# The first half of the turned context is issued from ScalarE's queue

**Profile.** The page is one execution under the profiler, slowest core; times in us unless marked ns, Lnnn a source line. Parts: engine busy times, 40 slices in busy tenths (PEclk is TensorE's granted clock), DMA queues, the critical chain, the costliest instruction groups (busy, mean ns, idle before and its releaser), DMA issues.

```text
span 159.0 us, 2899 instructions; the slowest of 8 cores (155.7 to 159.0 us)
## 1 busy us (share of the span) xinstructions
PE 150.2 (94%) x1049; PEld 120.5 (76%) x1049; DVE 106.5 (67%) x286; ACT 87.2 (55%) x158; POOL 32.5 (20%) x34
## 2 busy tenths in 40 slices
PE   7859999999999989999999999999999999899993
PEld 6844356677877978989866887888889977578992
DVE  1339565886669967747978699897538946755641
ACT  3005443359997966379684293946287512262630
POOL 2600314120129991000010100000000001115910
PEclk9995999999999999999999999999999999999999
DMA  4889999999999600057992029999999763000000
GB/s 97 201 297 292 266 220 351 314 304 335 312 292 289 267 10 0 4 150 262 272 325 86 0 66 332 293 232 323 329 362 391 246 167 106 6 0 0 0 0 33
DMA packets 9715, 31.13 MB, mean 196 GB/s; under 512 B 1499, under 2 KB 3558, under 8 KB 8166
## 3 DMA queue, kind: packets, MB, share of 16 engines
q1 hardware_dynamic: 9558, 30.96, 62.2%
q10 hardware_dynamic: 144, 0.00, 0.0%
HBM read 30.82 MB, written 0.13 MB: 195 GB/s over the span
## 4 chain that ended last, share of the span: by engine, by line
PE 69%; DVE 10%; DMA 10%; ACT 4%; issue 3%; SPq 2%; POOL 0%; DVEq 0%; ACTq 0%
PE ps L697 19%; PE ps L728 14%; DMA cn<-ctx_n 10%; PE ps L568 6%; PE ps L707 4%; PE ps L617 3%; PE ps L834 3%; PE ps L722 2%; PE ps L817 2%; PE ps L790 2%; PE ps L580 2%; PE ps L552 2%; PE ps L844 1%; PE ps L545 1%; DVE low_ring L1341 1%
## 5 line engine op out<-in xcount | busy, mean ns | idle before, releaser
L942 ACT ACTIVATE high_ring<-up_ring 128x1024 fp32r<-128x1024 f32 (+3 forms) x30 | 27.8, 976 | 7.2 <-DMA up_ring<-w_in 7.2
L728 PE MATMUL ps<-down_ring,ht 128*128 128x256 f32 (+2 forms) x116 | 27.8, 380 | 0.0
L1341 DVE TENSOR_TENSOR low_ring<-up_ring,high_ring 128x1024 fp32r<-128x1024 f32 (+2 forms) x24 | 26.2, 1129 | 0.0
L697 PE MATMUL ps<-high_ring,xt_h 128*128 128x512 f32 (+3 forms) x60 | 23.8, 399 | 0.0
L501 POOL TENSOR_TENSOR rstd<-var_eps,mhalf 128x1 f32<-128x1 f32 x8 | 4.7, 591 | 91.0 <-DVE var_eps L1194 80.7
L728 PEld LDWEIGHTS ps<-down_ring,ht 128*128 128x128 f32 (+2 forms) x116 | 20.7, 190 | 2.4 <-issue 0.3
L697 PE MATMUL ps<-low_ring,xt_h 128*128 128x512 f32 (+3 forms) x60 | 22.2, 372 | 0.0
L1039 ACT ACTIVATE s_act<-ps,rstd 128x512 f32<-128x512 f32 (+5 forms) x18 | 10.8, 602 | 13.0 <-PE ps L697 10.0
L697 PE MATMUL ps<-high_ring,xt_l 128*128 128x512 f32 (+3 forms) x60 | 17.4, 372 | 0.0
L519 POOL TENSOR_TENSOR low_ring<-up_ring,high_ring 128x1024 fp32r<-128x1024 f32 (+1 forms) x6 | 12.6, 2144 | 3.7 <-issue 3.7
L617 PE MATMUL ps<-kv_w,ct 128*128 128x512 f32 (+1 forms) x32 | 13.1, 546 | 0.0
(11 more groups left out here) (224 smaller groups left out, 250.6 us busy)
## 6 DMA issues: line engine op xcount, KB each, us to landing
up_ring<-w_in SPq DMA_DIRECT2D x11, 1024.0 KB, 9.6
down_ring<-w_in SPq DMA_DIRECT2D x12, 512.0 KB, 11.1
down_ring<-w_in SPq DMA_DIRECT2D x4, 384.0 KB, 10.6
up_ring<-w_in SPq DMA_DIRECT2D x2, 768.0 KB, 13.3
ct<-ctx_t SPq DMA_DIRECT2D x2, 512.0 KB, 8.0
cn<-ctx_n SPq DMA_DIRECT2D x1, 1024.0 KB, 15.3
up_ring<-w_in SPq DMA_DIRECT2D x2, 512.0 KB, 16.2
rest_w<-rest_in SPq DMA_DIRECT2D x1, 1024.0 KB, 18.5
```

Source lines behind the costliest of these rows:

```text
L697: last = pe.matmul(dst, src[:, k, :], half(g, a, a + group.width), start=p == 0, stop=p == len(parts) - 1)
L728: last = pe.matmul(ps[:, Y_BANK, 0:D], ht[0:size, g % 2, a:a + P], down_ring[0:size, slot, c * D:(c + 1) * D], start=first and c == 0, sto ...
L942: return act.activation(dst, src, ACT.Copy)
L1341: last = dve.tensor_tensor(low_halves(g, a, b), weights(g, a, b), highs(g, a, b).bitcast(F32), ALU.subtract)
```

**Starting point.**

| what | before |
|---|---|
| time, median of 3 runs | 161.01 us (159.91 to 161.83) |
| the profiled execution's own time | 160.82 us |
| span of its slowest core, core 2 | 159.0 us |
| spans of all cores | 155.7 to 159.0 us |
| TensorE matmul busy | 150.2 us, 94% |
| VectorE busy | 106.5 us, 67% |
| ScalarE busy | 87.2 us, 55% |
| GpSimd busy | 32.5 us, 20% |
| moved by DMA | 31.13 MB, mean 196 GB/s |
| chain that ended last: TensorE, DMA, VectorE, ScalarE | 69%, 10%, 10%, 4% |
| of it, waiting for the load of `cn` | 10% |

**Task.**

```python
# layer 0, attention: K_mem = V_mem = ctx_2048
x = x + _L0_xattn_ref(_layernorm(x), W_qkv, W_o, ..., ctx_2048, ctx_2048, 54)
    scores = coef * jnp.einsum('bsd,bnd->bsn', Q, K_mem)
    scores = scores - jnp.max(scores, axis=-1, keepdims=True)
    thr = jax.lax.top_k(scores, clip_k)[0][..., -1:]
    scores = jnp.where(scores < thr, -jnp.inf, scores)
    att = jax.nn.softmax(scores, axis=-1)
    out = jnp.einsum('bsn,bnd->bsd', att, V_mem)
    return out @ W_o.T
x = x + _L0_ffn_ref(_layernorm(x), ...)
# layers 1 to 3: attention to ctx_2048 and experts, in other forms
```

**Change tried.** SyncE no longer issues the load of `ct[:, 0]`, and goes from `attn0_w` to `ct[:, 1]` and on. ScalarE issues `ct[:, 0]` as its first instruction, ahead of `cvec`. Semaphores, sizes and all waits are the same.

```diff
@@ the program of SyncE
             sp.dma_start(x[:, :], x_in).then_inc(ld_x, 16)
             sp.dma_start(ident[:, :], ident_in).then_inc(ld_ident, 16)
             sp.dma_start(attn0_w[:, 0, :, :].rearrange("p k d -> p (k d)"), attn0_in[:, 0:K * D]).then_inc(ld_a0, 16)
-            for k in range(K):
-                sp.dma_start(ct[:, k, :], ctx_t[k * P:(k + 1) * P, :]).then_inc(ld_ct[k], 16)
+            sp.dma_start(ct[:, 1, :], ctx_t[P:2 * P, :]).then_inc(ld_ct[1], 16)
             for k in range(K):
                 sp.dma_start(kv_w[:, k, :], kv_in[:, k * 2 * D:(k + 1) * 2 * D]).then_inc(ld_kv[k], 16)
             sp.dma_start(cn[:, :, 0:D], ctx_n.rearrange("b p d -> p b d")).then_inc(ld_cn, 16)
@@ the program of ScalarE
+            act.dma_start(ct[:, 0, :], ctx_t[0:P, :]).then_inc(ld_ct[0], 16)
             act.dma_start(cvec[:, :], coef_in.rearrange("(o c) -> o c", o=1).broadcast_to([P, 4])).then_inc(ld_coef, 16)
             act.wait_ge(ld_coef, 16)
             act.activation(cwork[:, 0:1], cvec[:, 2:3], ACT.Exp, scale=-1.0)
```

**Outcome.** New time over old: 1.0054, so slower.

The changed kernel takes 161.19 us (median of 22 runs, lowest 160.73) against 160.83 us for the kernel before (22 runs, lowest 159.58). The ratio is 1.0054, 95% interval 1.0033 to 1.0075, or 0.9 us slower. It is formed from the fast runs of each kernel, which leaves out one of 179.48 us with the changed kernel, where the four cores of one die had a mean clock of 0.83 to 0.84, and the three slowest with the kernel before (162.05 to 162.43 us). The medians of all runs are only 0.36 us apart, and the means, without the one of 179.48 us, 0.47 us (161.31 against 160.84), so that the kernel became slower is better founded than by how much. The two profiled executions themselves took the same time, 160.82 and 160.80 us, so one pair of traces doesn't show the loss in its total; it shows it in its steps.

What follows compares the result with a forecast made beforehand. The prediction took the first 20 us to be bound by SyncE's issue slots and cn's 15.30 us transfer, then mostly TensorE work. Its sum was 161.0 - 0.5 = 160.5 us, range 159.3 to 161.8.

Steps and rivals of the forecast that it cites:

- cn sets the end of the stretch, so a slot earlier for cn reaches the end: First 20 us: TensorE's context product waits for cn's 15.30 us transfer until 19.6 us; cn issued 0.47 us earlier arrives nearly whole.
- A slot of SyncE is worth 0.3 to 0.5 us: SyncE's issue slots before cn: one fewer saves 0.43 + 0.04 us, ceiling 0.47 us, expected gain 0.3 to 0.5 us.
- The coefficients come later and cost nothing: ScalarE's queue: cvec issued 0.4 us later, unused before the first scores at 9.62 us, so no cost even behind 512 KB.
- The waits for the turned context shrink, and this is hidden behind cn: TensorE's scores: the 0.75 us wait goes, the 0.83 us one shrinks by 0.3 to 0.5 us; counted as nothing.
- The way to the slower side: x and the query weights are crowded, 162 us: Head of first attention: 512 KB delay x by 0.6 us, and query weights; clock falls earlier, 162 us; no separate chance given.

**Why the prediction was wrong.**

The prediction was 160.5 us, 0.5 us faster than the 161.0 it started from, within 159.3 to 161.8 us. The time, 161.19 us, lies in the range, which is wide enough to hold a gain and a loss, but the kernel became 0.54% slower (0.33 to 0.75%), 0.9 us, where a small gain was forecast. Two steps of the sum failed. Its only term, 0.5 us for an earlier cn, had next to nothing to win, and the delay of the loads that the queries need, which the prediction knew as a rival, stood in it at nothing.

**The main cause.** The change moves 512 KB in front of, and beside, the loads that the queries need: x (128 KB), the identity (64 KB) and the query weights (256 KB), 448 KB in all. From a second queue the 512 KB share the 16 transfer engines with them. On the mean of the eight cores x landed 1.55 us later (its statistics began at 5.42 instead of 3.87 us), the queries were stored 1.76 us later (10.14 instead of 8.38), and the finished scores were read 0.90 us later (12.15 instead of 11.25). That this is also the size of the loss in time is in part chance: the spans of that one pair of executions differ by only 0.41 us on the mean, as three cores of the kernel before were at half clock there. With SyncE's slot filled by a 1 KB load, so that only ScalarE's part of the change was left, the kernel took 1.0057 times the time of before, as great a loss, and cores at full clock (a mean of 0.997 or more) took 1.0 us more; with half of the bytes in ScalarE's queue x was late by 0.61 us, the scores by 0.37 us, cores at full clock took 0.44 us more, and the ratio was 1.0013, not told from 1. That ScalarE's early 512 KB cause the loss is thereby shown. When x was put ahead of the 512 KB, the query weights took its place: x was early at 3.71 us, the queries as late as ever at 9.99 us, the ratio 1.0058. So it takes the whole set of three loads, and the last one counts: in the changed kernel mostly x, with only ten dummy products between the transposes and the queries (2.34 us on six of the eight cores), and the query weights close behind it. No variant got the kernel back to its old time with all 512 KB in ScalarE's queue; held back until x had landed, or put behind x and the query weights, they landed late and the ratio was 1.019.

Step by step:

- *cn sets the end of the stretch, so a slot earlier for cn reaches the end.* Wrong, and the first error. The chain showed 15.30 us of cn on core 2, but the wait of TensorE's products for it there was 0.19 us; it was 0.57 us on core 5, and none on the other six. The row of the kernel before, core 2:

```profile
19.62 1.07 PE L580 MATMUL ps<-cn,ed 128*32 128x256 f32 x16 [0.19 <-DMA cn<-ctx_n]
```

  On core 4 cn was issued at 4.3 us, took 12.1 us, and so lay ready at 16.4 us, 2.5 us ahead of its product at 18.9 us. With the change cn was issued 0.45 us earlier there and no product waited for it. The long bar in a chain is the duration of the last releaser and not what an earlier release would win.
- *A slot of SyncE is worth 0.3 to 0.5 us.* Not seen. With the slot taken away from the change the ratio was 1.0057 instead of 1.0054, with intervals too wide to rule out 0.3 us; the scores were read at 11.98 us then, and at 12.15 us with the whole change. With a slot won by moving only x to ScalarE, the kernel was slower (1.0106, 1.0051 to 1.016), though its cores at full clock were not (156.95 against 157.17 us).
- *The coefficients come later and cost nothing.* Right: 7.22 us on the slowest core, ahead of the queries at 10.95 us. The room isn't endless: with the 512 KB held back until x had landed, `cvec` behind them took 10.03 us on core 2 and ended the wait.
- *The waits for the turned context shrink, and this is hidden behind cn.* The waits did go, 0.75 and 0.83 us on the slowest core of before to none on that of after, but mostly since the queries came later and found both halves there. And a gain there would not have been hidden: in the changed kernel the chain runs through the scores (11.69 us on the slowest core) and on through TensorE's work, and cn is not in it.
- *The way to the slower side: x and the query weights are crowded, 162 us.* This was what happened, at about its size (1.0 us against 0.9 measured), though the price of x was taken too low, 0.6 us by an even split of 225 GB/s (core 2 moved 217 GB/s from 3.5 to 7.0 us) against 1.55 measured, and it stood only as the rival. The clock, which that sentence expected to fall earlier, did not: no core of the profiled execution had a granted clock below 1.00 from 8 to 16 us, where three had been at 0.50 from 12 to 14 us before. TensorE's idle time now lies ahead of the transposes and no longer around the scores; that this moved the clock is argued from two traces and not shown. Over many runs the clock was much the same: a mean below 0.992 on 33 of 168 cores, and on 62 of 312 with the kernel before.

Why 1.55 and not 0.6 us: with the same 512 KB in pieces of 1 KB, as x has, instead of 4 KB, x was late by 0.26 us only, and beside 256 KB in pieces of 2 KB by 0.61 us. An even split of bytes would let the same 128 KB pass in all three. The engines thus seem to share by pieces rather than by bytes, and a queue with large pieces takes more. An estimate on that footing: beside 4 KB pieces x lets all 512 KB pass, which at 331 GB/s, the rate of the slowest core from 12.0 to 15.2 us, is 1.6 us. The page "DMA: Bandwidth & Descriptors" of the Trainium skill says in its section "Queues, rings and completion order" that each engine alternates between the queue rows at the boundary of packets, each of several descriptors; by that rule the trace agrees that larger pieces ahead delay more, and no run here shows how many pieces make one turn. The same page, in "Issuing engines are not separate DMA queues", says that starting transfers from several engines saves only the time to start them; by that rule this change could win its 0.47 us slot and cost nothing. Here the measurement decides: it cost 0.54%.

**What to carry to other kernels.**

Where the loads of a kernel's start fill the transfer engines, the order of landing is the schedule, and one queue in the order of need is a schedule that a second queue breaks: here what was issued beside the head delayed the head (x by 1.55 us), and what was issued beside the later loads landed late itself (up to 5.09 us of waiting on one core). Before moving a load to another queue, list the bytes whose landing comes before it on the critical chain, and, if its pieces are larger than theirs, price the delay with the full size of the moved load, here 512 KB for 1.55 us. And read a load's slack from the wait of its consumer on every core (0.57 us, 0.19 us and six times nothing here), not from its bar in the chain of one core.

**What the runs showed of the hardware.**

- Two queues seem to share the 16 engines by pieces: beside 512 KB in 4 KB pieces x was 1.55 us late, in 1 KB pieces 0.26 us, beside 256 KB in 2 KB pieces 0.61 us. The load in the smallest pieces lost most: the identity, in pieces of 512 bytes, took 6.80 us on one core beside the 1 KB pieces.
- A tiny load behind a large one in the same queue waits for it and for the share of the other queue: 2 KB took 2.9 us alone in its queue, 6.0 us behind 512 KB issued first (core 4), and 10.03 us behind 512 KB issued 2.2 us later.
- A wait for data can cost twice. With 4.33 us of TensorE idling for the turned context on one core, up to 12.48 us, the granted clock was 0.50 there from 12 to 16 us, the lower of the two levels (1.2 GHz), and all eight cores of that run ended with a mean clock of 0.978 to 0.989. It need not: 3.20 us of idling ahead of the transposes, up to 7.19 us on the slowest core of the changed kernel, was followed by a granted clock of 1.00 up to 16 us.
- The granted clock doesn't show every slow stretch. The same ten dummy products of 128x128 took 1.28 us on cores 4 and 6 of the kernel before and 2.34 us on the other six, between 5.1 and 8.2 us, with a granted clock of 1.00 on all eight.
